# Two decoder layers on one core: Hadamard units of the gated layer one in two tiles of the second attention's last heads, half their weights loaded in the preparation, and another order of the tail

### Which function is being tuned?

```python
def attention(x):                     # 16 heads, latent width 64, over all 2048 tokens, no mask
    kv_c, q_lat = linear(x, d_kv_w, d_kv_b), linear(x, d_q_w, d_q_b)
    q = concat([linear(q_lat, u_q), rope(linear(q_lat, qr_w, qr_b))])
    k = concat([linear(kv_c, u_k), rope(linear(kv_c, qr_w, qr_b))])
    probs = softmax(q @ k.T / sqrt(128 + 64))
    return linear(probs @ linear(kv_c, u_v), out_w, out_b)

def gated(x):                         # 256 -> 1024 -> 256
    x = fwht(x * SU_ug) / 64
    up, gate = x @ W_up.T * (Wscale_up * 64), x @ W_gate.T * (Wscale_gate * 64)
    x = fwht(silu(gate) * up * SU_dp) / 64
    return x @ W_down.T * (Wscale_dp * 64)

x = x + attention(layernorm(x))
x = x + gated(layernorm(x))
```

### Which lines change?

- A Hadamard unit stands in every second tile from the fourth-last tile of the head before the last (tiles 237, 239, ..., 251), all through one PSUM bank; ScalarE rounds it and VectorE takes its rest in the tile behind.
- The up weights, 1 MB, and the small inputs are loaded in the preparation; the gate weights in one DMA of 1 MB at tile 239. Before, both went in eight loads of 256 KB during the head before the last. To hold them, the rotary weights are kept once, scaled, and GpSimd takes the high and the low part of each head's when it places them; the two full-width rests on VectorE go.
- For the first head's keys and queries, VectorE adds all 128 partitions in one operation into two buffers in turn, ScalarE copies the keys' half, and GpSimd takes their rest.
- In the tail, statistics of rows start at tile 252, outputs of tiles 247 to 249 stand ahead of the last contexts, the root is taken by logarithm and exponential, the reciprocal goes, rows 0 to 3 are normalised ahead of the last tile's division, and the first transposes go ahead of outputs 250 and 251.

```diff
-        qr_hi = [sb(L, f"qr_hi{r}", [P, NH, C], F32R) for r in range(2)]
-        qr_lo = [sb(L, f"qr_lo{r}", [P, NH, C], F32R) for r in range(2)]
+        qr_w = [sb(L, f"qr_w{r}", [P, NH, C]) for r in range(2)]
+        w_up = sb(L, "w_up", [P, KD, INTER])
...
-                for w, src in ((wr_hi[r], qr_hi[r]), (wr_lo[r], qr_lo[r])):
-                    for rows in (rotary, latent):
-                        pool.tensor_copy(w[rows, rows], src[rows, head, :]).then_inc(weights_in, 1)
-                        done += 1
-                        pool.wait_ge(weights_in, done)
+                for rows in (rotary, latent):
+                    pool.tensor_copy(wr_hi[r][rows, rows], qr_w[r][rows, head, :]).then_inc(weights_in, 1)
+                    done += 1
+                    pool.wait_ge(weights_in, done)
+                for rows in (rotary, latent):
+                    pool.tensor_tensor(wr_lo[r][rows, rows], qr_w[r][rows, head, :], wr_hi[r][rows, rows].bitcast(F32),
+                                       ALU.subtract).then_inc(weights_in, 1)
...
-                def query_rest(r):
-                    dve.wait_ge(qr_high, r + 1)
-                    dve.scalar_tensor_tensor(out=qr_lo[r][:, :, :], in0=qr_s[r][:, :, :], scalar=scale_col[:, 0:1],
-                                             in1=qr_hi[r][:, :, :].bitcast(F32), op0=ALU.mult,
-                                             op1=ALU.subtract).then_inc(qr_low, 1)
+                def scale_bias(r):
...
-                    act.activation(qr_hi[r][:, :, :], qr_s[r][:, :, :], ACT.Copy, scale=scale_col[:, 0:1]).then_inc(qr_high, 1)
+                    act.activation(qr_w[r][:, :, :], qr_s[r][:, :, :], ACT.Copy, scale=scale_col[:, 0:1]).then_inc(qr_scaled, 1)
...
+            def sync():
+                sp.dma_start(w_up[:, :, :], wupT.rearrange("(k p) n -> p k n", p=P)).then_inc(up_loaded, 16)
+                sp.dma_start(had[:, :, :], c_had.rearrange("s p n -> p s n")).then_inc(small_loaded, 16)
+                sp.dma_start(su1[:, :], su_ug).then_inc(small_loaded, 16)
+                sp.dma_start(su2[:, :], su_dp).then_inc(small_loaded, 16)
+                sp.dma_start(wsc[:, :, :], ws_ug).then_inc(small_loaded, 16)
...
-        wug = sb(late, "wug", [P, 2, KD, INTER], side="right")
+        w_gate = sb(late, "w_gate", [P, KD, INTER], side="right")
+        w_raw = (w_up, w_gate)
...
-        units_at = {TILES - 2: (0, 1, 2), TILES - 1: (3, 4, 5), TILES: (6, 7)}
-        unit_places = [(2, 0), (2, 1), None, (0, 0), (0, 1), (1, 0), (1, 1), (2, 0)]
-
-        def unit_bank(i):
-
-            if unit_places[i] is None:
-                return psP[:, :]
-            r, m = unit_places[i]
-            return psS[:, r, m * BANK:(m + 1) * BANK]
+        units_at = {TILES - NT - 3 + 2 * i: i for i in range(len(spread_out))}
...
+        first_turn_banks = (psS[:, 2, 0:BANK], psS[:, 1, 0:BANK])
         turn_banks = (psS[:, 2, 0:BANK], psS[:, 2, BANK:2 * BANK])
 
+        def turn_bank(c, k):
+
+            return (turn_banks if c else first_turn_banks)[k]
...
         def steps():
 
-            yield ("rows", 0)
-            yield ("outputs", TILES - 7, TILES - 4)
+            yield ("rows", 4, 6)
             yield ("turn", 0)
+            yield ("rows", 6, 8)
+            yield ("outputs", TILES - 6, TILES - 4)
...
-                if unit_places[i] is not None:
-                    pe.wait_ge(exp_done, 2 * TILES - (2, 1, 0)[(unit_places[i][0] - 2) % 3])
-                if i == 7:
-                    pe.wait_ge(up_low, 1)
+                    pe.wait_ge(up_loaded, 16)
+                    pe.wait_ge(small_loaded, 4 * 16)
+                    pe.wait_ge(rotated, 8 * NH)
+                    pe.wait_ge(folded, 4 * NH)
+                else:
+                    pe.wait_ge(up_low, i)
+                if i == len(spread_out) // 2:
+                    pe.wait_ge(gate_loaded, 16)
                 for g in range(KD):
-                    ins = pe.matmul(unit_bank(i), had[:, bin(k & g).count("1") % 2, :], wug[:, u, g, c * BANK:(c + 1) * BANK],
+                    ins = pe.matmul(psP[:, :], had[:, bin(k & g).count("1") % 2, :], w_raw[u][:, g, c * BANK:(c + 1) * BANK],
...
-                    if q < 2:
-                        pe.wait_ge(up_low, (3, 2)[q])
+                    if q == 0:
+                        pe.wait_ge(up_low, len(spread_out))
+                    elif q == 1:
+                        pe.wait_ge(exp_done, 2 * TILES - 2)
...
+                if n == TILES + 1:
+                    output(TILES - INTO_TAIL + 1)
+                    output(TILES - INTO_TAIL + 2)
                 context(n - 2, 0)
                 context(n - 2, 1)
-                output(n - LATER)
-                for i in units_at.get(n, ()):
-                    spread(i)
+                if not in_tail(n - LATER):
+                    output(n - LATER)
+                if n == TILES - 1:
+                    output(TILES - INTO_TAIL)
+                if n in units_at:
+                    spread(units_at[n])
...
-                            pe.wait_ge(up_low, len(spread_out))
-                            pe.wait_ge(tail_added, 5)
+                            pe.wait_ge(exp_done, 2 * TILES)
+                        elif (c, k) == (1, 1):
+                            pe.wait_ge(tail_added, 4)
...
-                dve.reciprocal(rstd_f[:, some], rstd_f[:, some]).then_inc(dve_step.sem, 1)
-                dve.wait_ge(dve_step.sem, dve_step.next())
...
-            def first_keys(j):
+            def first_sum(j):
                 dve.wait_ge(rotated, 2 * j + 2)
-                dve.tensor_tensor(whole_k[rotary, :], rot[0][latent, :], rot[1][latent, :], ALU.add).then_inc(keys_summed, 1)
-
-            def rest_first_keys(j):
-                cols = slice(j * BANK, (j + 1) * BANK)
-                dve.wait_ge(round_done, 2 * j + 2)
-                dve.tensor_tensor(k_lo[0][rotary, cols], whole_k[rotary, :], k_hi[0][rotary, cols].bitcast(F32),
-                                  ALU.subtract).then_inc(keys_rested, 1)
-                dve.wait_ge(keys_rested, j + 1)
+                if j >= 2:
+                    dve.wait_ge(rests_done, j - 1)
+                    dve.wait_ge(keys_rested, j - 1)
+                one, two = first_rot[j % 2]
+                dve.tensor_tensor(first_whole[j % 2][:, :], one[:, :], two[:, :], ALU.add).then_inc(added_up, 1)
 
             for j in range(NB):
                 rotate(0, 3 * j)
                 rotate(0, 3 * j + 1)
-                if j:
-                    rest_first_keys(j - 1)
-                first_keys(j)
+                first_sum(j)
                 rest_first_fold(j)
-            rest_first_keys(NB - 1)
...
+                if n - 1 in units_at:
+                    low_weights(units_at[n - 1])
+                if TILES - 4 <= n < TILES:
+                    statistics((n - TILES + 4,))
                 if n == TILES - 1:
-                    for i in (0, 1, 2):
-                        low_weights(i)
-                    statistics(range(0, 5))
+                    statistics((4, 5))
                 if n == TILES:
-                    for i in (3, 4, 5):
-                        low_weights(i)
-                    statistics(range(5, NT // 2))
+                    statistics((7, 6))
                     variances(0)
-                if n == TILES + 1:
-                    statistics((NT // 2,))
-            for i in (6, 7):
-                low_weights(i)
+                    scales(0)
+            statistics((8, 9))
...
+            def copy_first_keys(j):
+                act.wait_ge(added_up, j + 1)
+                if j:
+                    act.wait_ge(keys_rested, j)
+                act.copy(whole_k[rotary, :], first_whole[j % 2][latent, :]).then_inc(keys_copied, 1)
...
-                act.activation(rstd_f[:, some], rstd_f[:, some], ACT.Sqrt).then_inc(root_ready, 1)
-
-            def rows(g):
-                act.wait_ge(mean_ready, g + 1)
-                for t in range(g * NT // 2, (g + 1) * NT // 2):
+                act.activation(rstd_f[:, some], rstd_f[:, some], ACT.Ln).then_inc(act_step.sem, 1)
+                act.wait_ge(act_step.sem, act_step.next())
+                act.activation(rstd_f[:, some], rstd_f[:, some], ACT.Exp, scale=-0.5).then_inc(root_ready, 1)
+
+            def rows(first, end):
+                act.wait_ge(mean_ready, first // (NT // 2) + 1)
+                for t in range(first, end):
...
+                if n == TILES + 2:
+                    rows(0, 4)
...
+            def rest_first_keys(j):
+                cols = slice(j * BANK, (j + 1) * BANK)
+                pool.wait_ge(round_done, 2 * j + 2)
+                pool.wait_ge(keys_copied, j + 1)
+                pool.tensor_tensor(k_lo[0][rotary, cols], whole_k[rotary, :], k_hi[0][rotary, cols].bitcast(F32),
+                                   ALU.subtract).then_inc(keys_rested, 1)
+                pool.wait_ge(keys_rested, j + 1)
...
```

(92 more changed lines are left out.)

41 lines of the change are left out of this document (17 added, 24 removed).

### What does the profiler show before the change?

One profiled execution on the slowest core, in us unless ns is written; L12 is line 12 of the kernel. 1 busy time (PEld: TensorE's weight loads), 2 busy tenths in 40 slices (PEclk: granted clock), 3 DMA queues, 4 the chain that ended last, 5 costly groups with the idle time before them and its releaser, 6 DMA issues.

```text
span 2410.6 us, 50541 instructions
## 1 busy us (share of the span) xinstructions
PE 2169.1 (90%) x18424; PEld 1585.9 (66%) x18512; DVE 2077.9 (86%) x3120; ACT 1825.2 (76%) x2616; POOL 1089.5 (45%) x1463
## 2 busy tenths in 40 slices
PE   4888888889997899999999999999999999979899
PEld 2444444456655677777777777777777777756687
DVE  6888888879997999999999999999999999887421
ACT  4877777756645888898888898888898988877411
POOL 3311211102225667666666656755756756622200
PEclk9999999989998999999999999999999999999899
DMA  3000000041000999999999999999999999999000
GB/s 132 1 2 1 2 1 2 1 99 34 5 1 1 167 193 196 194 202 196 195 193 197 197 199 193 194 199 192 196 199 194 195 197 195 198 195 198 15 18 18
DMA packets 1123542, 301.74 MB, mean 125 GB/s; under 512 B 1111456, under 2 KB 1120640, under 8 KB 1122432
## 3 DMA queue, kind: packets, MB, share of 16 engines
q1 hardware_dynamic: 1120448, 296.26, 71.1%
q10 hardware_dynamic: 2848, 2.23, 0.3%
HBM read 18.45 MB, written 2.10 MB: 9 GB/s over the span
## 4 chain that ended last, share of the span: by engine, by line
PE 22%; DVE 19%; DMA 11%; issue 10%; ACT 5%; POOL 1%; SPq 1%; DVEq 0%; ACTq 0%; POOLq 0%
DMA partsT<-parts 11%; DVE parts L1803 7%; DVE lows L1790 5%; DVE psS L1795 4%; PE psS L1740 4%; PE psOb L1660 3%; PE psS L1643 3%; PE psS L1645 2%; PE psS L1644 2%; ACT parts L1991 2%; ACT prob L1981 2%; PE psOb L1696 2%; PE psOb L1661 2%; DVE rot L1773 1%; PE psOb L1760 1%
## 5 line engine op out<-in xcount | busy, mean ns | idle before, releaser
L1803 DVE SCALAR_TENSOR_TENSOR parts<-prob,parts 128x1024 f16<-128x1024 f32 x512 | 678.1, 1325 | 38.1 <-ACT parts L1991 33.6
L1981 ACT ACTIVATE prob<-psS,shift 128x1024 f32<-128x1024 f32 x512 | 570.8, 1115 | 101.1 <-DVE psS L1795 94.3
L1991 ACT ACTIVATE parts<-prob 128x1024 f16<-128x1024 f32 x512 | 543.0, 1061 | 68.2 <-DMA partsT<-parts 64.4
L1643 PE MATMUL psS<-k_hi,q_lo 128*128 128x512 f32 x1024 | 445.3, 435 | 72.1 <-ACT prob L1981 61.6
L1660 PE MATMUL psOb<-kv,partsT 128*128 128x130 f16 x4096 | 401.8, 221 | 38.7 <-DMA partsT<-parts 38.1
L1660 PEld LDWEIGHTS psOb<-kv,partsT 128*128 128x128 f16 x4096 | 356.2, 97 | 116.5 <-issue 67.8
L1645 PE MATMUL psS<-k_hi,q_hi 128*128 128x512 f32 x1024 | 406.3, 397 | 0.0
L1644 PE MATMUL psS<-k_lo,q_hi 128*128 128x512 f32 x1024 | 404.9, 395 | 0.0
L1661 PE MATMUL psOb<-kv,partsT 128*128 128x66 f16 x4096 | 390.4, 193 | 0.0
L1661 PEld LDWEIGHTS psOb<-kv,partsT 128*128 128x128 f16 x4096 | 360.4, 98 | 1.0 <-issue 1.0
L1795 DVE TENSOR_SCALAR_CACHE_REDUCE psS<-psS,lows 128x1024 f32<-128x1024 f32 x256 | 328.4, 1283 | 1.8 <-PE psS L1645 1.8
(11 more groups left out here) (291 smaller groups left out, 4063.2 us busy)
## 6 DMA issues: line engine op xcount, KB each, us to landing
partsT<-parts SPq DMA_TRANSPOSE x512, 5.0
ef<-in_ewT SPq DMA_DIRECT2D x1, 2048.0 KB, 10.9
rf<-in_rwT SPq DMA_DIRECT2D x1, 2048.0 KB, 10.3
outw_s<-in_outwT SPq DMA_DIRECT2D x1, 2048.0 KB, 9.4
trig<-in_trig SPq DMA_DIRECT2D x2, 1024.0 KB, 10.8
out_x<-ot SPq DMA_DIRECT2D x16, 128.0 KB, 1.7
wug<-in_wupT SPq DMA_DIRECT2D x4, 256.0 KB, 3.4
wug<-in_wgateT SPq DMA_DIRECT2D x4, 256.0 KB, 4.1
```

Source lines behind the costliest of these rows:

```text
L1643: pe.matmul(bank, q_lo[:, slot, q], k_hi[b][:, k], start=True, stop=False)
L1803: dve.scalar_tensor_tensor(out=parts[:, s, 1, :], in0=prob[:, g, :], scalar=LIFT, in1=parts[:, s, 0, :], op0=ALU.mult, op1=ALU.subtract).t ...
L1981: act.activation(prob[:, g, :], psS[:, (2 * n + g) % 3, :], ACT.Exp, bias=shift[:, n % 2:n % 2 + 1], scale=-1.0).then_inc(exp_done, 1)
L1991: act.activation(parts[:, s, 0, :], prob[:, g, :], ACT.Copy, scale=LIFT).then_inc(high_done, 1)
```

### What were the times without the change?

| | before |
|---|---|
| median of 3 runs | 2410.9 us (2409.5 to 2412.89) |
| the profiled execution's own time | 2411.91 us |
| its span | 2410.6 us |
| TensorE busy | 2169.1 us (90%) |
| VectorE busy | 2077.9 us (86%) |
| ScalarE busy | 1825.2 us (76%) |
| GpSimd busy | 1089.5 us (45%) |
| granted TensorE clock, mean | 0.985 |
| first and last minimum of a tile's first half (256 in all) start at | 781.8 and 2209.3 us |
| last exponential starts at | 2216.08 us |
| first gate matmul starts at | 2242.68 us |

### What was predicted before the run?

The prediction took a serial, TensorE-paced run between the last score tile and the first gate matmul to set the end; terms -12 -3 -1 +2.5 gave about -13.5 us, so 2397.5 us, range 2391 to 2405.

### What happened to the run time?

Faster: a run takes 0.74% less time than it did.

| | before | changed |
|---|---|---|
| median of 4 runs | 2411.31 us | 2392.51 us (2389.52 to 2396.86) |
| ratio of the runs | 1 | 0.9926, interval 0.991 to 0.9943 |
| the profiled execution's own time | 2411.91 us | 2396.86 us |
| its span | 2410.6 us | 2395.5 us |

The kernel became 18.8 us faster by the medians. The profiled execution of the changed kernel is its slowest of four, so the two traces account for 15.1 us only. Five lines cut both traces: VectorE's minimum of the first tile's second half, the minimum of a first half at tiles 224, 240 and 255, and the first gate matmul.

The account below looks back on a forecast made before the run.

Parts of the forecast that it names:

- the units' 14 us of TensorE: Between last score tile and first gate matmul: all eight Hadamard units hold about 14 us of a serial run TensorE paces.
- one term of 12 us: Tail: units out, half the statistics earlier, four rows normalised earlier; first gate matmul near 2231, some 12 us sooner.
- The step of the forecast that was too short: Tail, new order: last low half near 2219.5, last context near 2225, four rows ready by 2226, split rows by 2230.
- The start: First head: halving VectorE's serial work per piece gains about 3 us; a query rest before a copy, about 1 us more.
- The units in the attention tiles: Last heads: about 1 us a tile free against a unit's 1.8 us; charged 0.3 us a unit, about 2.5 us.
- The forecast's way to a slower kernel: Attention tiles: each unit stalls the ring by its whole serial run, 26 us against 16 gained, about 2420 us; slower 0.04.
- its table load stays: Gated layer behind the first gate matmul: PE-paced, shifts as a whole, and its second table load stays.

### Why the prediction came out right, and where its terms were off

**Main cause.** The Hadamard units left the tail, and the tail was put in another order: the stretch from the last minimum to the first gate matmul fell from 33.4 to 24.9 us, 8.5 us of the 15.1 between the two traces and the largest part of the gain. With the units put back in the last three tiles and all else of the change kept, the kernel took 2401.7 us against 2392.5, half of the whole gain, and the stretch was 34.6 us; part of this loss comes from waits that only units and new order together have. The forecast named this cause. It took the units' 14 us of TensorE as part of a serial run, and that was too strong: with the units moved but the old order kept, the stretch was 29.1 us, only 4.3 less than before, and these hold what the new root gives too.

**The new order pays only with the units gone.** I had added moving the units, earlier statistics and earlier rows into one term of 12 us. It measured 8.5 us in the profiled pair. Units moved but the old order kept gave 29.1 us; the new order with the units still there gave 34.6, no gain at all; both together gave 23.1 to 25.2 in four kernels. The step of the forecast that was too short is the last contexts. Counted from the last minimum, I had four rows ready after some 17 us, the last context done after 16 and the first gate matmul after 22. Measured, the rows were ready after 18.3 us, but the last contexts ended only after 21.4, and the first gate matmul came after 24.9. TensorE had two outputs ahead of these contexts, which waited 4.0 us for a transposing DMA, and the transposes of the ready rows stand behind the contexts. TensorE's granted clock was 0.86 in this stretch and 0.90 before the change; what that cost is not separated.

**The start** was forecast at 3 us from the sums plus 1 us from the preparation. Alone it measured 4.35 us by the medians (2406.18 against 2410.53), and the lead of 3.9 us at the first tile's second half was still 5.4 us at the last minimum. The term held.

**The units in the attention tiles** were charged 2.5 us, on the ground that a unit's 1.8 us of TensorE exceeds the 1 us a tile that was free. No net cost can be seen: the last head took 85.3 to 86.1 us in the four traces with their matmuls in it, 85.4 to 87.0 in the three without units there, and 88.5 with the units' matmuls left out. TensorE went from 72.30 busy us of 87.00 to 80.86 of 86.10. The charge left out the clock, and two things offset each other here. In the kernel with the units put back at the end, the 13 tiles of that head in which the clock did not fall took 5.08 us on average, against 5.56 with units among them, so the tiles do grow, by 0.5 us each. But in all four traces without the matmuls TensorE's granted clock fell in that head from 2.4 to 1.2 GHz, once or twice, each time behind one or two waits of TensorE for transposed probabilities, 2.0 to 3.5 us in all, and a tile there took 8.1 to 9.8 us; in the four traces with the matmuls it stayed at 1.00. That the units' work kept the clock up fits all eight traces; no run tests it alone. The forecast's way to a slower kernel, the whole serial run of a unit in each tile, did not happen.

**The loads** had no term in the sum, and they are the part that I missed. Eight loads of 256 KB stood in the queue of the transposes during the head before the last. That head took 97.6 to 100.1 us in the three traces with them and 91.5 to 92.1 in the four with none of these loads in it; the granted clock was 0.98 with them and 1.00 without. Put back, with all else of the change kept, they made it 100.1 us instead of 92.1; ScalarE waited 12.1 us for transposed probabilities there instead of 3.1. The kernel took 2396.4 us instead of 2392.5, a difference that the runs' intervals do not separate. Between the two profiles that head gained 5.5 us. Whether the cost goes by loads or by bytes stays open: one load of 1 MB there made it 2.8 us longer.

**The second half of the norm.** I had written that its table load stays. Two loads stand there now, because the root became a logarithm and an exponential. The timeline of ScalarE after the change:

```profile
2218.62 0.21 ACT L2051 ACTIVATE rstd<-rstd 128x8 f32<-128x8 f32 x1 [1.68 <-DVE rstd L1884]
2218.86 0.21 ACT L2053 ACTIVATE rstd<-rstd 128x8 f32<-128x8 f32 x1
...
2244.66 1.28 ACT L2051 ACT_TABLE_LOAD   x1
2245.95 0.21 ACT L2051 ACTIVATE rstd<-rstd 128x8 f32<-128x8 f32 x1
2246.18 1.28 ACT L2053 ACT_TABLE_LOAD   x1
2247.47 0.21 ACT L2053 ACTIVATE rstd<-rstd 128x8 f32<-128x8 f32 x1
```

The first pair runs without a load, behind attention's exponentials; the second, behind the gated layer's Silu, loads before each. Before the change one load of 1.28 us, at 2260.91, stood before the square root there. From the first gate matmul to the end the kernel took 167.9 us before and 167.6 after. The Trainium skill, page "ScalarE: Activation LUTs", section "Table sets: the hidden batching unit", says that a logarithm followed by an exponential takes one table load, since one set holds both; this trace shows two, and the measurement decides. The same page of the Trainium skill, section "What ACT_TABLE_LOAD costs", gives about 1283 ns for the load itself, which agrees with the 1.28 us here.

The sum in the end: forecast -13.5 us, measured -18.8 by the medians. The tail fell short by 3.5, the tiles cost nothing net where 2.5 were charged, and the loads gave some 5.5 that the sum did not hold. That the time still came out inside the range is in part luck, since these misses went opposite ways.

### What carries over to other kernels?

Work that stands at the end of a program, where engines wait for one another, can be worth moving, but its own length says little of what that gives: taking 14 us of TensorE's work out was worth at most 4.3 us in one order of the tail and 9.7 in another. The same work in tiles paced by something else can cost nothing net, and the busiest engine's free time a tile is a poor bound for that; look at the granted clock in these tiles too. Loads in the queue that feeds a pipeline were paid for by the pipeline here, so look for what can be loaded before the pipeline starts. When two edits serve the same serial stretch, test each alone: here reordering gave nothing until the units were out of it.

### What did the runs show of the hardware?

The first gate matmuls took longer where the granted clock was lower. The first 24 gate matmuls of the kernel before, of the changed one and of the changed one with the old order (stretch, length, PE busy, granted clock, DMA share, GB/s):

```profile
2242.70:2250.10 7.40, 7.40 (x26) 0.77 0.00 0
```

```profile
2227.90:2233.80 5.90, 5.86 (x26) 1.00 0.16 30
```

```profile
2228.10:2235.50 7.40, 7.40 (x26) 0.77 0.00 0
```

The mean of 0.77 lies between TensorE's two levels (1.2 and 2.4 GHz), so a part of those 7.4 us ran at the lower one; the changed kernel ran at the full clock and took 1.5 us less. In the kernel before the clock had fallen at 2235.9 us already, while TensorE idled for 3.30 us, and was back at 2246.1. With the old order it fell at 2228.9, behind an idle time of 2.55 us; in the changed kernel TensorE had idled for 1.14 us ahead of these matmuls, and it did not fall. From the first gate matmul to the end the three took 167.9, 167.6 and 169.3 us. The last has the same two table loads in the second half of the norm as the changed kernel and the clock of the kernel before, so the sums fit a clock that gave back the 1.28 us of the second load; no run tests the load alone.

In the last head it is alike: the granted clock fell in all four kernels without the units' matmuls in these tiles, behind waits such as 2.88 us (units put back at the end) and 2.35 us (matmuls left out), and in none of the four whose TensorE had the matmuls to do there.
